# Loading x in one queue, grouping the rank product by array form, and a new order of the steps in an RWKV-6 layer with a gated FFN

**Profiler page.** One profiled execution on the slowest core, in us unless ns is written; L12 is line 12 of the kernel. 1 busy time (PEld: TensorE's weight loads), 2 busy tenths in 40 slices (PEclk: granted clock), 3 DMA queues, 4 the chain that ended last, 5 costly groups with the idle time before them and its releaser, 6 DMA issues.

```text
span 127.2 us, 3098 instructions; the slowest of 8 cores (125.2 to 127.2 us)
## 1 busy us (share of the span) xinstructions
PE 117.8 (93%) x1262; PEld 73.2 (58%) x1262; DVE 87.7 (69%) x155; ACT 62.1 (49%) x88; POOL 67.1 (53%) x61
## 2 busy tenths in 40 slices
PE   4998999999999999999999999999998999999640
PEld 2335345656335577847457748758746666985630
DVE  0345497899998656857972794473667678688990
ACT  0084721999948611534501796764434465613500
POOL 3201004034992389073795888755883698379000
PEclk9999999999999999999999999999999999999997
DMA  3899997900000000000000000000000000000224
GB/s 77 184 316 313 268 290 237 284 22 3 0 0 0 0 0 5 0 0 8 0 5 0 3 5 0 5 0 0 0 5 0 5 3 5 0 5 0 74 91 165
DMA packets 6494, 7.55 MB, mean 59 GB/s; under 512 B 1872, under 2 KB 5840, under 8 KB 6096
## 3 DMA queue, kind: packets, MB, share of 16 engines
q1 hardware_dynamic: 6064, 7.09, 19.3%
q10 hardware_dynamic: 416, 0.26, 0.7%
HBM read 6.31 MB, written 1.05 MB: 58 GB/s over the span
## 4 chain that ended last, share of the span: by engine, by line
PE 75%; DVE 11%; DMA 5%; issue 3%; ACT 1%; DVEq 1%; POOL 1%; ACTq 0%; POOLq 0%
PE proj_ps L1070 19%; PE front_ps L1070 17%; PE back_ps L1070 16%; PE ffn_ps L1070 11%; PE hid_ps L1070 10%; DMA xt<-in_x 5%; DVE yy L753 3%; DVE sgt L767 2%; DVE xn L724 1%; DVE delta L739 1%; PE back_ps L1295 1%; PE front_ps L1354 1%; ACT og L487 1%; DVE stats L708 1%; POOL rstd L620 1%
## 5 line engine op out<-in xcount | busy, mean ns | idle before, releaser
L608 POOL TENSOR_TENSOR hl<-hf,hh 128x512 f16<-128x512 f32 x16 | 18.8, 1177 | 15.0 <-ACT hf L402 10.4
L402 ACT ACTIVATE hh<-hid_ps,b_s,alpha 128x512 f16<-128x512 f32 x16 | 12.5, 779 | 13.5 <-PE hid_ps L1070 10.6
L314 POOL TENSOR_TENSOR yy<-yy,xnT 128x1024 f32<-128x1024 f32 x8 | 18.4, 2305 | 1.0 <-DVE yy L753 1.0
L1070 PE MATMUL proj_ps<-yy,wp_f 128*128 128x512 f32 x32 | 15.4, 602 | 0.1
L833 DVE COPY_PREDICATED PT<-masks_s,back_ps 128x512 f32<-128x512 uint8 x12 | 10.9, 909 | 5.7 <-PE back_ps L1070 5.6
L1070 PE MATMUL ffn_ps<-sign,hh 128*128 128x256 f16 x64 | 14.7, 273 | 0.0
L1070 PE MATMUL ffn_ps<-sign,hl 128*128 128x256 f16 x64 | 14.6, 273 | 0.0
L599 POOL TENSOR_TENSOR RK<-RK,D 128x256 f32<-128x256 f32 x10 | 8.5, 854 | 11.4 <-PE back_ps L1070 11.4
L846 DVE TENSOR_TENSOR RK<-RK,D 128x512 f32<-128x512 f32 x10 | 9.6, 962 | 4.2 <-PE back_ps L1070 4.2
L402 ACT ACTIVATE hf<-hid_ps,b_s,alpha 128x512 f32<-128x512 f32 x16 | 12.4, 773 | 0.0
L1070 PE MATMUL hid_ps<-xh,sign 128*128 128x512 f16 x32 | 12.3, 383 | 0.0
(11 more groups left out here) (115 smaller groups left out, 220.2 us busy)
## 6 DMA issues: line engine op xcount, KB each, us to landing
w_cols_s<-in_w_cols SPq DMA_DIRECT2D x1, 1024.0 KB, 9.0
vf<-in_w_rows SPq DMA_DIRECT2D x1, 1024.0 KB, 9.8
gate<-in_w_cols SPq DMA_DIRECT2D x1, 1024.0 KB, 8.0
out_y<-xt SPq DMA_DIRECT2D x4, 256.0 KB, 2.3
xt<-in_x SPq DMA_DIRECT2D x3, 256.0 KB, 8.1
xt<-in_x ACTq DMA_DIRECT2D x1, 256.0 KB, 6.8
wx_s<-in_wx SPq DMA_DIRECT2D x1, 256.0 KB, 5.6
wp_f<-in_wv SPq DMA_DIRECT2D x1, 256.0 KB, 7.8
```

The lines of the kernel that those rows point to most:

```text
L314: eng.tensor_tensor(y, y, xnT[:, p, :, 1:T + 1], ALU.add).then_inc(y_ready[o], 1)
L402: last = act.activation(dst[:, m % 2, :], hid_ps[:, :], ACT.Gelu, bias=b1_s[:, m:m + 1], scale=alpha1[:, m:m + 1])
L608: pool.tensor_tensor(hl[:, m % 2, :], hf[:, m % 2, :], hh[:, m % 2, :], ALU.subtract)\
L1070: last = pe.matmul(dst, a, b, start=start and k == 0, stop=stop and k == len(pairs) - 1, skip_group_check=True)
```

**Starting point.**

| | before |
|---|---|
| median of 3 runs | 129.17 us (129.13 to 141.56) |
| profiled execution | 129.0 us, span of its slowest core 127.2 us (cores 125.2 to 127.2) |
| PE (TensorE) busy | 117.8 us, 93% |
| DVE (VectorE) busy | 87.7 us, 69% |
| POOL (GpSimd) busy | 67.1 us, 53% |
| ACT (ScalarE) busy | 62.1 us, 49% |
| chain that ended last | PE 75%, DVE 11%, DMA 5%, issue 3% |
| granted TensorE clock, cores | 0.990 to 0.997 |

**Task.**

```python
xn = layernorm(x)                                  # x: (16, 512, 256) f32
delta = shift_by_one_token(xn) - xn
xp = tanh((xn + delta * mu0) @ W_x0.T)             # 5 ranks of 32: the "rank product"
mus = einsum(xp, W_x2) + x_bias                    # mu_r, mu_w, mu_k, mu_v, mu_g
r, k, v, g = ((xn + delta * mu_i) @ W_i.T for i in "rkvg")
w = -exp(tanh((xn + delta * mu_w) @ W_w1.T) @ W_w2.T + b_w2)
# scan over 512 tokens, 4 heads:
#   o_t = r_t (S + u k_t v_t);  S = exp(w_t) S + k_t v_t
o = groupnorm(scan(r, k, v, w, bonus)) * gn_weight + gn_bias
s = (o * silu(g)) @ W_o.T
# FFN with binarized weights: alpha = mean |w| of a row, times sign(w)
h = gelu(xn @ (alpha1 * sign(w1)).T + b1)          # 1024 hidden
out = x + s * silu(h @ (alpha2 * sign(w2)).T + b2)
```

**Change tried.** The second half of row 0's x is issued by SyncE right behind the first. The rank product first makes all sums of its 64-column outputs and then all of its 128-column outputs. The rows of w1 are loaded in two halves, the second behind x of row 1, and alpha1 is made in two halves, of which the first four FFN tiles need only the first. The warming has three products and three fills in place of six and six. A step `begin` (a one-column Copy on ScalarE) is new. The lists of all four compute engines have a new order; parts of them follow.

```diff
@@ loads
             do(load_x, ROW0, 0)
+            do(load_x, ROW0, 1)
             sp.dma_start(wx0_s[:, :, :], wx0).then_inc(wx0_loaded, 16)
...
-            sp.dma_start(w1_rows_s, w1_rows).then_inc(w1_rows_loaded, 16)
+            do(load_w1_rows, ROW0, 0)
             for dst, src in mix_loads:
                 sp.dma_start(dst[:], src).then_inc(mix_loaded, 16)
             do(load_x, ROW1, 0)
             do(load_x, ROW1, 1)
+            do(load_w1_rows, ROW0, 1)
@@ scalar
+            def begin(n, p):
+                act.wait_ge(zeros_ready, 1)
+                act.activation(begun_s[:, :], minus_half[:, 0:1], ACT.Copy)
...
                 if m == 0:
-                    once(act, alpha1_ready, n)
+                    once(act, alpha1_ready, n, 1)
                     once(act, mix_loaded, n, 16 * len(mix_loads))
+                if m == HM:
+                    once(act, alpha1_ready, n, 2)
...
             do(load_mu0, ROW0)
-            do(load_x, ROW0, 1)
             do(wx0_split, ROW0)
             do(x_out, ROW0)
-            do(sign_in, ROW0)
             do(x_high, ROW0)
             do(xp_tanh, ROW0, 0)
+            do(sign_in, ROW0)
             do(xp_tanh, ROW0, 1)
             do(gelu, ROW0, 0)
+            do(w_tanh, ROW0)
+            do(gelu, ROW0, 1)
+            do(x_out, ROW1)
             do(sign_out, ROW0)
-            do(w_tanh, ROW0)
-            do(x_out, ROW1)
             do(x_high, ROW1)
-            do(gelu, ROW0, 1)
             do(decay, ROW0)
...
             do(gelu, ROW0, 6)
+            do(begin, ROW0)
+            do(g_tanh, ROW0, 1)
             do(gelu, ROW0, 7)
-            do(g_tanh, ROW0, 1)
@@ gpsimd
+            do(mu0_keep, ROW0)
             do(ln_power, ROW0, 0)
-            do(mu0_keep, ROW0)
@@ vector
-            def alpha_in(n, p):
-                dve.wait_ge(w1_rows_loaded, 16)
-                dve.tensor_reduce(alpha1[:, :], w1_rows_s[:, :, :], AX_X, ALU.add, apply_absolute_value=True)\
+            def alpha_in(n, p, h):
+                half = slice(h * HM, (h + 1) * HM)
+                dve.wait_ge(w1_rows_loaded[h], 16)
+                dve.tensor_reduce(alpha1[:, half], w1_rows_s[:, half, :], AX_X, ALU.add, apply_absolute_value=True)\
                     .then_inc(alpha1_sum, 1)
...
             do(x_low, ROW0)
-            do(alpha_in, ROW0)
-            do(place_ww2, ROW0)
+            do(alpha_in, ROW0, 0)
+            do(mix, ROW0)
             do(ln_stats_step, ROW1, 0)
             do(ln_stats_step, ROW1, 1)
-            do(mix, ROW0)
+            do(mix_part, ROW0, 1, 0)
             do(ln_apply, ROW1, 0)
-            do(mix_part, ROW0, 1, 0)
             do(ln_apply, ROW1, 1)
+            do(place_ww2, ROW0)
@@ tensor, rank
+                last_sum = len(sums) - 1
                 for k, (ready, count, w, y) in enumerate(sums):
-                    begin, end = k == 0, k == len(sums) - 1
                     pe.wait_ge(ready, count)
                     for t in range(2):
                         last = mm(front_ps[2 * R * t:2 * R * (t + 1), 0:HT],
-                                  [(w[:, 0:2 * R], y[:, t * HT:(t + 1) * HT])], start=begin, stop=end)
-                    if end:
-                        last.then_inc(rank_psum, 1)
-                    last = mm(front_ps[:, T:2 * T], [(w[:, P:2 * P], y)], start=begin, stop=end)
+                                  [(w[:, 0:2 * R], y[:, t * HT:(t + 1) * HT])], start=k == 0, stop=k == last_sum)
+                last.then_inc(rank_psum, 1)
+                for k, (ready, count, w, y) in enumerate(sums):
+                    last = mm(front_ps[:, T:2 * T], [(w[:, P:2 * P], y)], start=k == 0, stop=k == last_sum)
                 last.then_inc(rank_psum, 1)
@@ tensor, start of the list
-            warm_up(6)
+            warm_up(3)
+            do(fill, ROW0, 1)
             do(x_transpose, ROW0, 0)
             do(x_transpose, ROW0, 1)
-            do(fill, ROW0, 2)
+            do(fill, ROW0, 1)
+            do(fill, ROW0, 1)
             do(rank, ROW0)
-            do(fill, ROW0, 2)
-            do(fill, ROW0, 2)
+            do(ffn1, ROW0, 0)
             do(mus, ROW0, 0)
-            do(ffn1, ROW0, 0)
             do(mus, ROW0, 1)
             do(mus_quad, ROW0, 0)
             do(w_rank, ROW0)
+            do(ffn1, ROW0, 1)
             do(x_transpose, ROW1, 0)
             do(x_transpose, ROW1, 1)
@@ tensor, end of the list
             do(attend, ROW1, 1)
             do(ffn2, ROW1, 6)
             do(ffn2, ROW1, 7)
-            do(o_proj, ROW0, 0, 1)
-            do(o_proj, ROW0, 1, 1)
+            do(g_proj, ROW1, 0)
+            do(o_transpose, ROW1, 0)
             do(g_proj, ROW1, 1)
-            do(o_transpose, ROW1, 0)
             do(o_transpose, ROW1, 1)
```

More of the change, by code:

```diff
@@ L58, in rwkv6_gated_ffn @@
     HP = NH // 2
+    HM = MT // 2
     BANK = 512
@@ L76, in rwkv6_gated_ffn @@
         mu0_s = sb("mu0_s", [P, HB], F32)
+        begun_s = sb("begun_s", [P, 1], F32)
         keep_s = sb("keep_s", [P, HB], F32)
@@ L175, in rwkv6_gated_ffn @@
         sign2_done = sem("sign2_done")
-        w1_rows_loaded = sem("w1_rows_loaded")
+        w1_rows_loaded = [sem(f"w1_rows_loaded{h}") for h in range(2)]
         w2_abs_done = sem("w2_abs_done")
@@ L332, in load_x, with load_w1_rows @@
                 load_half(sp, p, h)
+            def load_w1_rows(n, p, h):
+                half = slice(h * HM, (h + 1) * HM)
+                sp.dma_start(w1_rows_s[:, half, :], w1_rows[:, half, :]).then_inc(w1_rows_loaded[h], 16)
             def store(n, p, b):
@@ L363, in _ @@
         def _(act):
-            def load_x(n, p, h):
-                load_half(act, p, h)
+            def begin(n, p):
+                act.wait_ge(zeros_ready, 1)
+                act.activation(begun_s[:, :], minus_half[:, 0:1], ACT.Copy)
             def load_mu0(n, p):
@@ L453, in v_out @@
                 if b == 0:
-                    once(act, alpha1_sum, n)
+                    once(act, alpha1_sum, n, 2)
                 act.wait_ge(v_psum, HB * p + b + 1)
@@ L524, in _ @@
             do(xp_tanh, ROW1, 0)
-            do(gelu, ROW0, 3)
             do(xp_tanh, ROW1, 1)
             do(k_out, ROW0)
+            do(gelu, ROW0, 3)
             do(gelu, ROW0, 4)
@@ L533, in _ @@
             do(gelu, ROW0, 6)
+            do(begin, ROW0)
+            do(g_tanh, ROW0, 1)
             do(gelu, ROW0, 7)
-            do(g_tanh, ROW0, 1)
+            do(gelu, ROW1, 0)
             do(w_tanh, ROW1)
-            do(gelu, ROW1, 0)
             do(kt_out, ROW0)
@@ L541, in _ @@
             do(o_square, ROW0, 0)
+            do(o_square, ROW0, 1)
             do(r_out, ROW1)
-            do(o_square, ROW0, 1)
+            do(gelu, ROW1, 2)
+            do(z_tanh, ROW0)
             do(k_out, ROW1)
[L545 to L549, removed]
             do(gelu, ROW1, 3)
             do(gelu, ROW1, 4)
+            do(v_out, ROW1, 0)
+            do(o_affine, ROW0, 0)
+            do(v_out, ROW1, 1)
+            do(o_affine, ROW0, 1)
             do(gelu, ROW1, 5)
-            do(g_tanh, ROW1, 0)
+            do(gelu, ROW1, 6)
             do(kt_out, ROW1)
-            do(gelu, ROW1, 6)
-            do(z_tanh, ROW0)
             do(gelu, ROW1, 7)
@@ L559, in _ @@
             do(o_square, ROW1, 1)
+            do(g_tanh, ROW1, 0)
+            do(o_affine, ROW1, 0)
             do(g_tanh, ROW1, 1)
-            do(o_affine, ROW1, 0)
             do(o_affine, ROW1, 1)
@@ L657, in _ @@
             do(mix_sum, ROW0, 1)
+            do(planes, ROW0)
             do(mix_sum, ROW0, 2)
@@ L661, in _ @@
             do(h_low, ROW0, 3)
+            do(diagonal_in, ROW0)
+            do(k_step, ROW0, 0)
             do(h_low, ROW0, 4)
-            do(diagonal_in, ROW0)
             do(mix_sum, ROW0, 4)
-            do(k_step, ROW0, 0)
             do(k_step, ROW0, 1)
@@ L668, in _ @@
             do(k_step, ROW0, 2)
+            do(h_low, ROW0, 6)
+            do(mix_sum, ROW1, 1)
             do(k_step, ROW0, 3)
-            do(h_low, ROW0, 6)
             do(h_low, ROW0, 7)
             do(k_step, ROW0, 4)
-            do(mix_sum, ROW1, 1)
             do(k_step, ROW0, 5)
@@ L676, in _ @@
             do(h_low, ROW1, 0)
+            do(z_bias, ROW0)
             do(mix_sum, ROW1, 3)
-            do(mix_sum, ROW1, 4)
             do(h_low, ROW1, 1)
@@ L681, in _ @@
             do(o_power, ROW0, 1)
+            do(h_low, ROW1, 2)
             do(diagonal_in, ROW1)
             do(k_step, ROW1, 0)
-            do(h_low, ROW1, 2)
+            do(h_low, ROW1, 3)
             do(k_step, ROW1, 1)
-            do(h_low, ROW1, 3)
             do(k_step, ROW1, 2)
+            do(h_low, ROW1, 4)
             do(k_step, ROW1, 3)
-            do(h_low, ROW1, 4)
             do(k_step, ROW1, 4)
@@ L692, in _ @@
             do(h_low, ROW1, 5)
-            do(z_bias, ROW0)
             do(h_low, ROW1, 6)
+            do(mix_sum, ROW1, 4)
             do(h_low, ROW1, 7)
```

(160 more changed lines are left out.)

1 line of the change is left out of this document (removed).

**Outcome.** Slower: a run takes 3.9% more time than it did.

The changed kernel took 134.1 us where the kernel before took 129.1 us: ratio 1.0394, 95% interval 1.036 to 1.0428, so it is slower.

What follows compares the result with a forecast made beforehand. TensorE, busy 117.8 of 127.2 us, was taken to set the time. Savings of 2.1 us (x), 1.1 and 0.35 (grouping) and 1.7 (fills) sum to 5.2; less 1.2 charged, this gave 125.2 us, range 123.0 to 127.8.

Steps and rivals of the forecast that it cites:

- Half 1 of x lands near 5 us, and the rank product starts near 10.0: At the start: x's second half, queued behind the first, lands at about 5 us, so rank starts 2.1 us earlier.
- Grouping by form saves 1.1 us in row 0 and 0.35 in row 1: In the rank products: row 0 changes array form three times fewer (1.1 us), row 1 once less (0.35 us).
- The fills behind the rank product give way, 1.7 us: Behind rank: the four fills (1.73 us) give way to the first FFN product, needed anyway, saving 1.7 us.
- Whatever the start saves reaches the end, unless the new order opens gaps: From 12.14 us to the last projection TensorE waits at most 1.0 us, so the 5.2 us saved should reach the end.
- 1.2 us charged against it: Deduction of 1.2 us for VectorE taking row 1's statistics behind the first mix, the late w2 load and the tail.
- The rival named for slower: Before rank: shorter warming leaves gaps, TensorE falls to 0.86 us a pass, about 132 us; any slowdown over 2% got 0.05.
- The tail: At the end: both gate projections stand around the transposes, the second waiting about 0.9 us for VectorE.

**Why the prediction was wrong.**

Predicted were 125.2 us (123.0 to 127.8) and 0.76 for faster by over 2%; measured were 134.1 us against 129.1, slower by 3.9%.

**Main cause.** The change opened idle gaps on TensorE between 20 and 42 us, and behind them the granted clock of one or two cores fell to its lower level (1.2 in place of 2.4 GHz; a projection of 2.00 us took 3.78). On the slowest core the fall lasted from about 43 to 54 us, and that core took 132.3 us where the cores without a fall took 127.7: 4.5 of the 5 us. With nothing changed but extra products of constants in those gaps, every core stayed at a clock of 0.989 or more in all four runs and the kernel took 130.4 us. The kernel before had no gap over 0.3 us in that stretch on any core. The other cores gained nothing either, because these waits, 5.5 us in all, had used up a head start of 5.35 us: TensorE reached at 41.75 us the point that it had reached at 41.54 us before. The last 0.6 us of a core without a fall are short waits for VectorE later on, 1.1 us up to row 1's attention against 0.5 before.

The Trainium skill describes in TensorE: Matmul & The Clock Gate, section "A second HAM failure mode: psum-queue depth-cycling", a kernel in which TensorE stands idle for short moments between groups of matmuls so often that its clock goes back and forth between the half and the full one. The trace agrees in kind, with a fall that cost 4.5 us behind waits of 0.5 to 1.5 us each.

**"Half 1 of x lands near 5 us, and the rank product starts near 10.0": right.** VectorE went through both halves from 4.0 us without waiting for the second. The rank product started at 9.4 to 9.95 us on the eight cores against 10.9 to 12.1, 2.0 us earlier in the median (2.1 predicted). What then held the transposes on core 3 was no longer x but the identity matrix, 0.64 us, and the scaled copies of wx0, taken as ending at 9.2 us as before, ended at 8.6.

**"Grouping by form saves 1.1 us in row 0 and 0.35 in row 1": right.** Row 0's product took 5.41 us against 6.46, 1.05 less. Row 1's took 2.83 us on a core where it did not wait, against 3.26 (3.50 less a wait of 0.24), 0.43 less.

**"The fills behind the rank product give way, 1.7 us": right in size.** The four products of zeros behind row 0's rank product made room for an FFN product. From the end of the rank product to the product behind the mu products it took 3.31 us against 4.92, 1.6 less. At that point core 3 was 5.35 us ahead of the slowest core of before (3.8 to 5.1 us with each core against itself).

**"Whatever the start saves reaches the end, unless the new order opens gaps", with 1.2 us charged against it: this step failed.** The new order opened 5.5 us of gaps and, behind them, a fall of the clock worth 4.5 us on the slowest core, which no term of the sum held. TensorE was 93% busy before, but between 22.5 and 34 us it was busy because it and VectorE, busy 11.07 of 11.5 us, kept pace. A head start on one of the two is only time if the other can follow. It could not: from its first mix on, VectorE took 17.0 us to the last input of row 1's rank product, against 11.1. Most of the 5.9 us more is accounted for: about 2.3 are row 1's statistics and 0.45 a copy, which before had lain in idle time ahead of the mix; 0.74 is a mix step moved forward; 1.4 is one subtraction that took 2.12 us instead of 0.68 while GpSimd worked; 0.8 is a wait for TensorE. I had seen the statistics and sized them right (2.4 us), but set them against the sum as part of a round 1.2 us and not against the one engine that had no room. With VectorE's early order alone put back, the cores at full clock spanned 124.3 to 125.5 us, 2.5 us less than in the changed kernel, and the two runs without a fall took 127.4 and 128.0 us, faster than before. The clock still fell on some core in most runs of that kernel, and the median of nine was 129.8 us.

**Whether the new order as a whole is to blame stays open.** With all four old lists, the new start and alpha1 in two halves the kernel took 131.9 us. On its slowest core TensorE waited 3.24 us because GpSimd's old list takes a constant that landed late ahead of row 1's second normalisation: an order made for one set of arrival times does not fit another. But a further wait of 2.1 to 2.4 us, on all cores, came from the second half of alpha1 put ahead of the w2 sum, and that is not the old order. In the changed kernel the same placement costs the wait of 1.46 us; with the w2 sum put first it took 131.4 us in place of 134.1, with shorter falls and no head start back.

**The loads decide too.** In the kernel with VectorE's early order put back, TensorE waited 1.12 us for the FFN's input on a core where w2 had landed in time, and 3.25 us on one where ScalarE stood 1.77 us before its load; the second came back at half pace. With fillers on top, the longest wait moved to row 0's first mix, 0 to 1.9 us by core, behind late loads of w1 and of row 1's x. TensorE of the kernel before never waited for these. Why the loads land at different times from core to core was not explained.

**The rival named for slower had the mechanism, and the place wrong.** I expected the shorter warming to let the clock fall before the rank product, 132 us. It did not: the 512-column products of the rank product ran at the full pace, two passes in 0.86 us. The fall came 30 us later, behind gaps of the new order. To be slower by over 2% in any way I gave 0.05, and that 132 us lies near the 134.1 measured is luck.

**The tail: harmless.** The second gate projection waited 0.50 us for VectorE and the transposes 0.29; before, the last projection had waited 1.0. From the start of row 1's attention to the end of the span it took 18.0 us both before (109.16 to 127.2) and after (core 2, 109.80 to 127.8).

**What to carry to other kernels.**

When one engine is over 90% busy, look in each stretch for a second one that is nearly as busy beside it: an earlier start of the first is worth only the room the second has, and steps that lie in the second's idle time must stay ahead of it when the order is changed. Price a new gap on TensorE by more than its length, since a fall of the clock behind it can cost several times as much (here 4.5 us, the last wait before it 1.46), and with several cores the slowest one sets the time; read the span and clock of every core before any row. Where gaps can't be closed, a few products of constants in front of the waits are a cheap test of whether the clock is what is being lost, and here they paid (134.1 to 130.4 us, still over the 129.1 of before).

**What the hardware showed that I had not expected.**

- The clock fell behind several short waits and no long one. On core 3 no wait between 18 and 42 us was over 1.46 us, and they summed to 5.5 (1.46, 1.18, 1.12, 0.99, 0.47 and 0.25). The clock fell only at about 43 us, nearly two microseconds after the last wait, with TensorE busy again.
- Cores with almost the same waits fared differently: core 2 and cores 4 to 7 had the same five within a tenth of a microsecond and kept 0.992 or more. In the two counted runs the fall of 4.5 us hit core 3, then cores 3 and 4. Core 1 had its own fall at 30 to 33 us, behind a wait of 1.74 us, and lost only little (span 127.5 us): its next wait, for GpSimd, shrank to 0.25 us, where core 0 waited 1.45. Why the one and not the other, no run here shows.
- A subtraction of 128 x 512 f32 on VectorE took 2.12 us beside a long addition of GpSimd (2.00 us, from 29.38) and 0.68 us elsewhere. It had started at 29.82 us and ended 0.56 us after the addition did. The next step of VectorE took 2.45 us beside the second addition (1.99 us, from 31.94) and also ended 0.55 us after it; it is 0.75 us elsewhere. The kernel before had the second collision (2.52 us) and not the first. The Trainium skill says in SBUF — State Buffer, section "SBUF: two separate sides", that the two engines lock a shared pair of ports for a whole instruction, in cases such as two SBUF inputs on VectorE; the trace agrees, with 1.4 us more for the subtraction.
- A change of the array's form between f32 products cost about 0.17 us, an estimate: row 0's rank product took 1.05 us less (6.46 to 5.41) with six changes fewer (three rounds of two). The Trainium skill says in TensorEngine Tiling (Array Packing), section "Key Properties", that a change of tiling mode drains TensorE; the time saved agrees with that, the drain itself is not a row of the trace.
